# The last 64 columns of the last image computed in two sets of rows instead of two groups of column pairs

## The chip, the cores and the metric

The program runs on the 8 cores of one Trainium2 chip. Every core runs the same instructions on its own two images of a batch of 16; no core waits for another. The metric is the device time in microseconds of the slowest core. The engines of a core work side by side, each through its own list of instructions, and meet only at semaphores: TensorE (PE in the profile), VectorE (DVE), ScalarE (ACT), GpSimd (POOL) and SyncE (SP). SP and ACT also issue DMA transfers, each on a queue of its own.

## The reference

Two layers on `x` of 16 x 64 x 128 x 128 floats. The first is a product of the lowest 20 x 20 modes of a Hartley transform with a weight, back to space, a 9-wide blur over batch, channels, rows and columns, and a mask that zeroes all columns in the middle. The second is what the end of the kernel computes:

```python
    # layer 0: spectral product, blur, mask over the columns
    y = dht_2d(out_ht) / (H * W)
    y = gaussian_smoothing_4d(y)
    x = y * mask
    # layer 1
    out = _bn(x, bn0_g, bn0_b, bn0_m, bn0_v)
    out = _conv3x3(out, w1)
    out = _bn(out, bn1_g, bn1_b, bn1_m, bn1_v)
    out = _prelu(out, prelu1_a)
    out = _conv3x3(out, w2)
    out = _bn(out, bn2_g, bn2_b, bn2_m, bn2_v)
    out = out + x
    out = _prelu(out, prelu2_a)
    return out
```

## The kernel before, in words

Most of the span goes to loading `x`, the transform, the mixing of modes and the first image. This document is about the end: the second (last) image's second convolution, its last sums, and the stores of the result.

The partitions hold 64 channels twice, once for even and once for odd columns, so a unit of work is a column pair `e`. Of the 128 columns those in the middle (36 to 93) are the same value along a row and are filled by copies; the others are computed in nine groups of four pairs, `g` = 0 to 8, per image. `n = 9 * b + g` numbers the groups over both images, so groups 7 and 8 of the last image are n = 16 and n = 17. Their eight pairs are the sixteen columns 20 to 35.

The second 3 x 3 convolution works on two rows at once with a minimal-filtering scheme: four combinations of rows `m` = 0 to 3 are multiplied by prepared weights and recombined. For a group:

1. DVE (`lo`, L862) writes the low part `v_lo` of the operand. `v_hi` comes from ACT (`hi`, L618). These lie in a ring of 12 slots, one per column pair, and slot 12 (`VS`) repeats the first slot of the next turn. For group 8 slot 12 must hold the pair after the last one, which is the wrapped copy that DVE puts there (L980, L981, semaphore `wrapped`).
2. PE (`conv2`) computes products of m = 1, 2 into one bank (12 matmuls of 256 columns, L1189, "part 0"), then those of m = 0, 3 into another (12 matmuls, "part 1") and adds the smoothed input by 4 to 6 matmuls with `rowfun` (L1214, semaphore `conv_full`).
3. ACT copies the bank of m = 1, 2 to `m12` (L629). POOL makes sums and differences of it, `pq` (L396, L397).
4. DVE adds `pq` and the other bank, `y2` (L880), then applies the last activation, `y3` (L890).
5. ACT and DVE put `y3` with its sign into `obuf`, the whole image in SBUF: partitions 0 to 63 are the 64 channels of rows 0 to 63 (half 0), partitions 64 to 127 those of rows 64 to 127 (half 1). In the last four groups ACT writes half 0 (two instructions, L595) and DVE half 1 (two, L916).

For the last group DVE does step 4 in two halves (`last_sums`, L901 and L909), so that ACT may begin with half 0.

An image is stored by 8 DMAs of 512 KB, each 16 rows of one half: 64 partitions of 8 KB. Those of the first image are issued by SP in four pairs (half 0, then half 1) during the second image. Those of the last image wait for the last group's columns: SP issues the four of half 0, ACT the four of half 1. The order of everything is written out by hand in loops `step(b, g, more)` of every engine.

Of the kernel before, what the change touches and what calls it, by code (L numbers as in the profile page):

```python
# [5 lines left out]
ACT = mybir.ActivationFunctionType  # L6
# [120 lines left out]
def conv_seq_kernel(nc, x, wmix, wconv, pcol, prow, fwd, f2tab, cblur, ytab, lift, rowfun, ident, out):  # L127
    with ExitStack() as ctx:
# [60 lines left out]
        v_lo = sb("v_lo", [128, VS + 2, 4, N // 2], F32R)  # L189
        m12 = sb("m12", [128, 4, 2, N // 2])  # L190
        pq = sb("pq", [128, 4, 2, N // 2])
        y2 = sb("y2", [128, 2, 512])
# [113 lines left out]
        def yt_second_part(engine, t):  # L306
            part = slice(4 * t, 4 * t + 4)
            return engine.tensor_tensor(yt_lo[:, part, :], yt[:, part, :], yt_hi[:, part, :].bitcast(F32), ALU.subtract)

        def column_pieces(n, pieces):  # L310
# [19 lines left out]
        def _(sp):  # L330
# [40 lines left out]
        def _(pool):  # L371
# [19 lines left out]
            def sums_and_differences(g):  # L391

                pool.wait_ge(m12_out, g + 1)
                if g > 0:
                    pool.wait_ge(y2_ready, g)
                pool.tensor_tensor(pq[:, :, 0], m12[:, :, 0], m12[:, :, 1], ALU.add)  # L396
                pool.tensor_tensor(pq[:, :, 1], m12[:, :, 0], m12[:, :, 1], ALU.subtract).then_inc(pq_ready, 1)  # L397

# [68 lines left out]
        def _(act):  # L467
# [155 lines left out]
            def step(b, g, more):  # L623
                if g >= 0:
                    act.wait_ge(m12_full, G * b + g + 1)
                    if G * b + g > 0:

                        act.wait_ge(pq_ready, G * b + g)
                    act.activation(m12[:, :, :, :], bank[:, B_BANK, :].rearrange("p (e s h) -> p e s h", e=4, s=2),  # L629
                                   ACT.Copy).then_inc(m12_out, 1)  # L630
                if g + LA < more:
# [49 lines left out]
            for written in cols_out:  # L681
                act.wait_ge(written, G * B)
            for part in range(FILL):
                store_rows(act, B - 1, 1, slice(part * C // FILL, (part + 1) * C // FILL))

        @block.vector
        def _(dve):
# [186 lines left out]
            def sum2(b, g):  # L874

                dve.wait_ge(pq_ready, G * b + g + 1)
                dve.wait_ge(conv_full, G * b + g + 1)
                if G * b + g >= 2:
                    dve.wait_ge(y3_ready, G * b + g - 1)
                dve.tensor_tensor(y2[:, (G * b + g) % 2].rearrange("p (e h s) -> p e s h", e=4, s=2), pq[:, :, :, :],  # L880
                                  bank[:, A_BANK[g % 3], :].rearrange("p (e s h) -> p e s h", e=4, s=2),
                                  ALU.add).then_inc(y2_ready, 1)
# [8 lines left out]

            def last_sums():


                n, g = B * G - 1, G - 1
                dve.wait_ge(pq_ready, n + 1)
                dve.wait_ge(conv_full, n + 1)
                dve.wait_ge(y3_ready, n - 1)
                for half in range(2):
                    part = slice(half * 32, half * 32 + 32)  # L900
                    dve.tensor_tensor(y2[:, n % 2].rearrange("p (e h s) -> p e s h", e=4, s=2)[:, :, :, part], pq[:, :, :, part],  # L901
                                      bank[:, A_BANK[g % 3], :].rearrange("p (e s h) -> p e s h", e=4, s=2)[:, :, :, part],
                                      ALU.add).then_inc(y2_ready, 1)
                for written in cols_out:
                    dve.wait_ge(written, n - 1)
                for half in range(2):
                    dve.wait_ge(y2_ready, n + 1 + half)
                    y, y_out = (t[:, n % 2].rearrange("p (e h) -> p e h", e=4)[:, :, half * 64:half * 64 + 64] for t in (y2, y3))
                    dve.scalar_tensor_tensor(y_out, y, A2, y, ALU.mult, ALU.max).then_inc(y3_ready, 1)  # L909

            def columns(b, g):

                n = G * b + g
                dve.wait_ge(y3_ready, n + 1 + (n == B * G - 1))
                for dst, src, sign in column_pieces(n, SCATTERED_LAST_BY_DVE if n >= EVEN_FROM else SCATTERED_BY_DVE):
                    last = dve.tensor_scalar(dst, src, sign, None, ALU.mult)  # L916
                last.then_inc(cols_out[1], 1)

            def step(b, g, more):
# [13 lines left out]
                if g > 0:  # L933
                    columns(b, g - 1)
                if (b, g) == (B - 1, G - 1):
                    last_sums()
                elif g >= 0:
                    sum2(b, g)
                if g + LA < more:
                    pair_sums(b, g + LA)  # L940
                if g >= 0 and (b, g) != (B - 1, G - 1):
                    final_sum(b, g)
# [33 lines left out]
            for g in range(1, G):  # L976
                if g == G - 2:

# [7 lines left out]
        def _(pe):  # L986
# [192 lines left out]
            def conv2(b, g, more, part):  # L1179
                halves = {m: bank[:, bk, :].rearrange("p (e s h) -> p e s h", e=4, s=2)[:, :, s]  # L1180
                          for m, bk, s in ((0, A_BANK[g % 3], 0), (3, A_BANK[g % 3], 1), (1, B_BANK, 0), (2, B_BANK, 1))}

                def products(ms, t):


                    at = 4 * (g % 3) + t
                    for m in ms:
                        for k, (w, v) in enumerate(((w_hi[1], v_hi), (w_hi[1], v_lo), (w_lo[1], v_hi))):
                            last = pe.matmul(halves[m], w[:, 2 * m + t, :], v[:, at:at + 4, m, :],  # L1189
                                             start=t == 0 and k == 0 and m == ms[0],  # L1190
                                             stop=t == 1 and k == 2 and m == 2)
                    return last

                if part == 1:
# [195 lines left out]
```

## Time and profile before

| | us |
|---|---|
| median of 3 runs (338.19 to 340.49) | 338.52 |
| the profiled execution | 338.85 |
| its span on the slowest core (core 0), first to last instruction | 337.1 |
| spans of the eight cores | 334.4 to 337.1 |

The profile is of core 0 in one execution. Its span is 1.75 us shorter than that execution's own time; the rest lies around the first and the last instruction. A row of the timeline has the start, the duration, the engine, the line, what is written and read, and in brackets the idle time ahead of it with the engine that ended it. A row of the windows gives, for one stretch, the busy time of each engine, the granted clock of PE, the mean busy share of the core's 16 DMA engines and the GB/s that they moved.

### The profile page before, as it was taken

The page shows a single profiled execution, that of the slowest core. Times are in us where ns is not written, and L with a number is a line of the kernel's source. Part 1 is how long each engine was busy: PE and PEld are TensorE (multiplying, and loading weights), DVE is VectorE, ACT ScalarE, POOL GpSimd, SP SyncE. Part 2 cuts the span into 40 slices and gives each one's busy share as a digit, 9 for nine tenths or more (in the row PEclk, how much of TensorE's full clock was granted, in tenths as well). Part 3 has the DMA queues.
Part 4 walks back from the last instruction along what each step waited for, and adds up shares of the span by engine and source line. Part 5 has one row for each costly group of instructions (what it writes and reads, how often), then busy time and mean ns, then how long its engine had stood idle before and what let it go on. Part 6 is the DMA issues. An engine that isn't in the chain of part 4 may idle for free.

```text
span 337.1 us, 6931 instructions; the slowest of 8 cores (334.4 to 337.1 us)
## 1 busy us (share of the span) xinstructions
PE 292.8 (87%) x2328; PEld 280.7 (83%) x2328; DVE 236.5 (70%) x355; ACT 218.1 (65%) x324; POOL 99.0 (29%) x116
## 2 busy tenths in 40 slices
PE   0799999999999898999999999999999998969400
PEld 0799998888999898899998798999999997969400
DVE  0578887788988787656565348998787886776800
ACT  2667765767877667210025568899998999989500
POOL 8000000000000000022685048466564465663300
PEclk9999999999999999999999999999999999968955
DMA  6999999999999999997000000000000005870087
GB/s 148 329 332 337 332 342 339 318 318 336 339 340 336 334 320 323 337 336 259 8 2 2 1 0 2 2 0 4 2 0 0 3 1 126 196 180 0 3 243 255
DMA packets 13546, 59.70 MB, mean 177 GB/s; under 512 B 1740, under 2 KB 2504, under 8 KB 12488
## 3 DMA queue, kind: packets, MB, share of 16 engines
q1 hardware_dynamic: 13192, 57.16, 52.6%
q10 hardware_dynamic: 320, 2.10, 1.9%
q8 instruction: 20, 0.33, 0.4%
q14 instruction: 14, 0.11, 0.1%
HBM read 50.87 MB, written 8.39 MB: 176 GB/s over the span
## 4 chain that ended last, share of the span: by engine, by line
PE 41%; DMA 30%; ACT 10%; DVE 6%; issue 4%; SPq 2%; POOL 1%; ACTq 0%; DVEq 0%; POOLq 0%
DMA ring<-in_x_dram 30%; PE bank L1189 9%; PE bank L1057 7%; PE bank L1139 7%; PE bank L1175 4%; ACT obuf L595 3%; PE bank L1105 3%; PE bank L1040 3%; DVE x_lo L750 3%; ACT x_hi L484 2%; PE bank L1020 2%; PE bank L1214 2%; PE bank L1151 2%; SPq L340 2%; ACT obuf L605 1%
## 5 line engine op out<-in xcount | busy, mean ns | idle before, releaser
L750 DVE TENSOR_TENSOR x_lo<-ring,x_hi 128x1280 fp32r<-128x1280 f32 (+1 forms) x65 | 95.0, 1467 | 18.6 <-ACT x_hi L484 17.8
L484 ACT ACTIVATE x_hi<-ring 128x1280 fp32r<-128x1280 f32 (+1 forms) x65 | 81.6, 1259 | 40.3 <-DMA ring<-in_x_dram 39.9
L1020 PE MATMUL bank<-x_hi,fwd_split 128*80 128x256 f32 x640 | 86.1, 285 | 16.4 <-ACT x_hi L484 16.0
L1020 PEld LDWEIGHTS bank<-x_hi,fwd_split 128*80 128x80 f32 x640 | 77.5, 151 | 20.8 <-issue 20.6
L1189 PE MATMUL bank<-v_hi,w_hi 128*128 128x256 f32 x144 | 43.1, 299 | 5.3 <-ACT v_lo L612 4.5
L302 POOL TENSOR_TENSOR xx<-hbuf 64x40 f32<-64x40 f32 (+1 forms) x8 | 2.7, 337 | 141.6 <-ACT hbuf L495 138.7
L1026 PE MATMUL bank<-x_lo,fwd_split 128*80 128x256 f32 x320 | 44.2, 284 | 0.0
L595 ACT ACTIVATE obuf<-y,coef 64x256 f32<-64x256 f32 (+2 forms) x56 | 38.9, 695 | 3.3 <-DVE y L890 1.6
L1189 PE MATMUL bank<-v_hi,w_lo 128*128 128x256 f32 x144 | 41.1, 285 | 0.0
L1189 PE MATMUL bank<-v_lo,w_hi 128*128 128x256 f32 x144 | 41.0, 285 | 0.0
L1026 PEld LDWEIGHTS bank<-x_lo,fwd_split 128*80 128x80 f32 x320 | 37.3, 148 | 0.0
L1189 PEld LDWEIGHTS bank<-v_hi,w_hi 128*128 128x128 f32 x144 | 28.1, 195 | 6.5 <-issue 6.2
L396 POOL TENSOR_TENSOR pq<-m 128x256 f32<-128x256 f32 x18 | 17.1, 951 | 40.5 <-ACT m L629 39.4
L386 POOL TENSOR_TENSOR v_f<-act_f 128x512 f32<-128x512 f32 x18 | 21.3, 1182 | 24.5 <-DVE act_f L847 24.3
L1189 PEld LDWEIGHTS bank<-v_lo,w_hi 128*128 128x128 f32 x144 | 28.1, 195 | 0.3
L1189 PEld LDWEIGHTS bank<-v_hi,w_lo 128*128 128x128 f32 x144 | 28.0, 194 | 0.0
L862 DVE TENSOR_TENSOR v_lo<-v_f,v_hi 128x1024 fp32r<-128x1024 f32 x18 | 23.5, 1307 | 5.5 <-ACT v_hi L618 4.1
L847 DVE SCALAR_TENSOR_TENSOR act_f<-neg,coef,bank 128x512 f32<-128x512 f32 x18 | 13.4, 743 | 15.0 <-ACT neg L589 15.0
L1057 PE MATMUL bank<-xx,ring 128*128 128x112 f32 x200 | 22.5, 275 | 0.0
L1057 PEld LDWEIGHTS bank<-xx,ring 128*128 128x128 f32 x200 | 22.4, 192 | 0.0
L740 DVE COPY tbuf<-bank 128x160 f32<-128x160 f32 x32 | 14.4, 449 | 10.0 <-PE bank L1000 10.0
L618 ACT ACTIVATE v_hi<-v_f 128x1024 fp32r<-128x1024 f32 x18 | 19.0, 1056 | 2.2 <-PE bank L1214 1.6
(133 smaller groups left out, 500.1 us busy)
## 6 DMA issues: line engine op xcount, KB each, us to landing
ring<-in_x_dram SPq DMA_DIRECT2D x63, 640.0 KB, 16.7
ring<-in_wmix_dram SPq DMA_DIRECT2D x10, 640.0 KB, 19.2
out_dram<-obuf SPq DMA_DIRECT2D x12, 512.0 KB, 5.7
out_dram<-obuf ACTq DMA_DIRECT2D x4, 512.0 KB, 10.9
w_f<-in_wconv_dram SPq DMA_DIRECT2D x1, 768.0 KB
f_sb<-in_f2tab_dram SPq DMA_DIRECT2D x1, 487.0 KB, 18.6
ring<-in_x_dram SPq DMA_DIRECT2D x1, 384.0 KB, 15.7
prow_sb<-in_prow_dram SPq DMA_DIRECT2D x1, 320.0 KB, 17.3
```

The costliest lines, as they stand in the source:

```text
L386: pool.tensor_tensor(v[:, :, 0:4:3, :], a[:, :, 0:N].rearrange("p e (h s) -> p e s h", s=2), a[:, :, 2:2 + N].rearrange("p e (h s) -> p e ...
L396: pool.tensor_tensor(pq[:, :, 0], m12[:, :, 0], m12[:, :, 1], ALU.add)
L484: act.activation(x_hi[:, n % 2, part], ring[:, n % XR, part], ACT.Copy).then_inc(x_hi_ready, 1)
L595: last = act.activation(dst, src, ACT.Copy, scale=sign)
L618: last = act.activation(v_hi[:, at:at + 4], v_f[:, (G * b + j) % AR], ACT.Copy)
L750: dve.tensor_tensor(x_lo[:, n % 2, part], ring[:, n % XR, part], x_hi[:, n % 2, part].bitcast(F32), ALU.subtract).then_inc(x_lo_ready, 1)
L862: last = dve.tensor_tensor(v_lo[:, at:at + 4], v_f[:, n % AR], v_hi[:, at:at + 4].bitcast(F32), ALU.subtract)
L1020: pe.matmul(full, fwd_split[:, t, i * NF:i * NF + BF], x_hi[:, n % 2, i * XW:(i + 1) * XW], start=i + t == 0, stop=False)
L1026: last = pe.matmul(full, fwd_split[:, 0, i * NF:i * NF + BF], x_lo[:, n % 2, i * XW:(i + 1) * XW], start=False, stop=i == BI - 1)
L1057: last = pe.matmul(flat[:, at:at + MIX_WIDE], ring[:, n % XR, m * 128:(m + 1) * 128], xx[cut][:, x_at:x_at + MIX_WIDE], start=True, stop=True)
L1139: last = pe.matmul(bank[:, z_bank(b, n), 0:12 * NP], w[:, 2 * kh + t, :], v[:, 12 * k + t:12 * k + t + 12, :], start=m == 0, stop=m == len ...
L1189: last = pe.matmul(halves[m], w[:, 2 * m + t, :], v[:, at:at + 4, m, :], start=t == 0 and k == 0 and m == ms[0], stop=t == 1 and k == 2 an ...
```

## The change

The eight pairs of groups 7 and 8 are taken together, in two sets of rows. The first set (in the place of n = 16) is rows 0 to 31 of both halves, the second (n = 17) rows 32 to 63 of both. Every matmul, sum and copy has as many elements as before; the shape is 8 pairs by 32 rows-in-a-half instead of 4 by 64. After the first set SP stores rows 0 to 31 of both halves (4 DMAs), after the second SP stores the rest of half 0 (2 DMAs) and ACT the rest of half 1 (2 DMAs).

What goes with it:

- PE's first product of the first set needs the low parts of group 8 (`v_lo_ready` at 18) and `wrapped`. DVE makes the two wrapped copies one group earlier.
- The smoothed input is added by 3 matmuls on the unsplit `rowfun_sb`, 128, 192 and 192 columns, instead of 6 (group 7) or 4 (group 8).
- The last set's sums are made in one piece like all others (2 instructions on DVE instead of 4).

```diff
+            if n >= B * G - 2:
+                part, w0 = n - B * G + 2, 2 * (4 * (G - 2) + 1 - EPAD - 1)
+                for half, par in pieces:
+                    src = y3[par * C:(par + 1) * C, n % 2].rearrange("p (e t h) -> p t e h", e=8, t=2)[:, half]
+                    dst = obuf[half * C:(half + 1) * C, B - 1, part * 32:part * 32 + 32, w0 + par:w0 + par + 15:2]
+                    yield dst.rearrange("p h e -> p e h"), src, SIGN2[par * C:(par + 1) * C]
+                return
...
             sp.wait_ge(last_mid_ready, FILL)
+            for written in cols_out:
+                sp.wait_ge(written, G * B - 1)
+            for part in range(FILL // 2):
+                for t in range(2):
+                    store_rows(sp, B - 1, t, slice(part * C // FILL, (part + 1) * C // FILL))
             sp.wait_ge(cols_out[0], G * B)
-            for part in range(FILL):
+            for part in range(FILL // 2, FILL):
                 store_rows(sp, B - 1, 0, slice(part * C // FILL, (part + 1) * C // FILL))
...
-            for part in range(FILL):
+            for part in range(FILL // 2, FILL):
                 store_rows(act, B - 1, 1, slice(part * C // FILL, (part + 1) * C // FILL))
...
-                if g == G - 2:
+                if g == G - 3:
                     dve.wait_ge(kept, 1)
                     dve.tensor_copy(v_lo[:, VS], v_lo[:, VS + 1])
                     dve.tensor_copy(v_hi[:, VS], v_hi[:, VS + 1]).then_inc(wrapped, 1)
                 step(1, g, G)
...
+                by_rows = G * b + g >= B * G - 2
+                ne, at0 = (8, 4 * ((G - 2) % 3)) if by_rows else (4, 4 * (g % 3))
...
+                            src, dst = v[:, at:at + ne, m, :], halves[m]
+                            if by_rows:
+                                i = 16 * (g - G + 2)
+                                src = src.rearrange("p e (t h) -> p e t h", t=2)[:, :, :, i:i + 16]
+                                dst = dst.rearrange("p e (t h) -> p e t h", t=2)
...
+                    if by_rows:
+                        i = 16 * (g - G + 2)
+                        first, end = 4 * (G - 2), 4 * G
+                        for turn in range(first // 3, end // 3):
+                            n0 = max(first, 3 * turn)
+                            dst = bank[:, A_BANK[g % 3], (n0 - first) * 64:(3 * turn + 3 - first) * 64].rearrange(
+                                "p (e s h) -> p e s h", s=4, h=16)
+                            fun = rowfun_sb[:, n0 - 3 * turn:3, :].rearrange("p e (s h) -> p e s h", s=4)[:, :, :, i:i + 16]
+                            last = pe.matmul(dst, yt[:, turn, :], fun, start=False, stop=turn == end // 3 - 1)
+                        last.then_inc(conv_full, 1)
+                        return
...
                 pe.wait_ge(v_lo_ready, G * b + g + 1)
+                if by_rows:
+                    pe.wait_ge(v_lo_ready, B * G)
+                    pe.wait_ge(wrapped, 1)
```

On DVE, around group 6 of the last image, before. `v_lo` is the low part of group 8, `obuf<-y3` writes columns, `L980` and `L981` are the wrapped copies, `y2` is the first and `y3` the last sum:

```order
L862 TENSOR_TENSOR v_lo<-v_f,v_hi 128x1024 [waits v_hi_ready]
L916 TENSOR_SCALAR obuf<-y3,coef 64x4x64 [waits y3_ready]
L916 TENSOR_SCALAR obuf<-y3,coef 64x4x64
L880 TENSOR_TENSOR y2<-pq,bank 128x4x2x64 [waits pq_ready,conv_full,y3_ready]
L890 SCALAR_TENSOR_TENSOR y3<-y2,pcol_sb 128x512 [waits y2_ready,cols_out_act,cols_out_dve]
L980 COPY v_lo<-v_lo 128x256 [waits kept]
L981 COPY v_hi<-v_hi 128x256
L916 TENSOR_SCALAR obuf<-y3,coef 64x4x64 [waits y3_ready]
```

The same stretch after the change:

```order
L980 COPY v_lo<-v_lo 128x256 [waits kept]
L981 COPY v_hi<-v_hi 128x256
L882 TENSOR_TENSOR v_lo<-v_f,v_hi 128x1024 [waits v_hi_ready]
L918 TENSOR_SCALAR obuf<-y3,coef 64x4x64 [waits y3_ready]
L918 TENSOR_SCALAR obuf<-y3,coef 64x4x64
L901 TENSOR_TENSOR y2<-pq,bank 128x4x2x64 [waits pq_ready,conv_full,y3_ready]
L911 SCALAR_TENSOR_TENSOR y3<-y2,pcol_sb 128x512 [waits y2_ready,cols_out_act,cols_out_dve]
L918 TENSOR_SCALAR obuf<-y3,coef 64x4x64 [waits y3_ready]
```

The two copies moved from behind the last sum of group 6 to ahead of the low part of group 8.

On SP, the stores of the last image and the wait for all of them, before. The first two rows are the first image's last pair:

```order
L326 DMA out_0_dram<-obuf 64x2048 [waits mid_ready]
L326 DMA out_0_dram<-obuf 64x2048
L326 DMA out_0_dram<-obuf 64x2048 [waits last_mid_ready,cols_out_act]
L326 DMA out_0_dram<-obuf 64x2048 x3
L128 UNCONDITIONAL_BRANCH [waits stored0,stored1]
```

And after:

```order
L340 DMA out_0_dram<-obuf 64x2048 [waits mid_ready]
L340 DMA out_0_dram<-obuf 64x2048
L340 DMA out_0_dram<-obuf 64x2048 [waits last_mid_ready,cols_out_act,cols_out_dve]
L340 DMA out_0_dram<-obuf 64x2048 x3
L340 DMA out_0_dram<-obuf 64x2048 [waits cols_out_act]
L340 DMA out_0_dram<-obuf 64x2048
L128 UNCONDITIONAL_BRANCH [waits stored0,stored1]
```

SP has six stores instead of four: four (half 0, 1, 0, 1) behind the first set's columns on both engines, and two of half 0 behind the second set's; ACT has two of half 1 instead of four.

## Rows read from the trace of the kernel before

**Rows 1.** The page's head: span of the slowest core
```profile
span 337.1 us, 6931 instructions; the slowest of 8 cores (334.4 to 337.1 us)
```

**Rows 2.** Timeline, 320 to 338 us: the issue of the last image's stores
```profile
320.23 5.64 SPq L326 DMA_DIRECT2D out_dram<-obuf  x4
320.28 6.41 ACTq L326 DMA_DIRECT2D out_dram<-obuf  x4
```

**Rows 3.** Waits of SP: total us, times, longest
```profile
SPq L368 <- DMA out_dram<-obuf: 10.9, 1, 10.9
```

**Rows 4.** Windows of core 0; last two columns DMA busy share and GB/s
```profile
320.00:321.30 1.30, 0.00 (x0) 0.00 (x0) 0.00 (x0) 0.15 (x1) 0.00 (x0) 0.50 0.00 0
292.30:297.10 4.80, 3.98 (x33) 3.61 (x31) 3.78 (x6) 4.76 (x8) 4.23 (x5) 1.00 0.90 218
321.30:324.00 2.70, 0.00 (x0) 0.00 (x0) 0.00 (x0) 0.00 (x0) 0.00 (x0) 0.50 1.01 212
...
326.00:334.00 8.00, 0.00 (x0) 0.00 (x0) 0.00 (x0) 0.00 (x0) 0.00 (x0) 0.50 0.98 344
334.00:336.50 2.50, 0.00 (x0) 0.00 (x0) 0.00 (x0) 0.00 (x0) 0.00 (x0) 0.50 0.30 125
321.30:336.50 15.20, 0.00 (x0) 0.00 (x0) 0.00 (x0) 0.00 (x0) 0.00 (x0) 0.50 0.88 276
```

**Rows 5.** Timeline of DVE, 306 to 320.5 us
```profile
307.26 1.23 DVE L862 TENSOR_TENSOR v_lo<-v_f,v_hi 128x1024 fp32r<-128x1024 f32 x1 [0.59 <-ACT v_hi L618]
...
311.04 1.19 DVE L890 SCALAR_TENSOR_TENSOR y<-y,pcol_sb 128x512 f32<-128x512 f32 x1 [0.24 <-DVE y L880]
312.16 0.82 DVE L980 CAST v_lo<-v_lo 128x256 fp32r<-128x256 f32 x1
312.90 0.28 DVE L981 CAST v_hi<-v_hi 128x256 fp32r<-128x256 f32 x1
313.22 0.92 DVE L916 TENSOR_SCALAR obuf<-y,coef 64x256 f32<-64x256 f32 x2
314.17 0.69 DVE L880 TENSOR_TENSOR y<-pq,bank 128x512 f32<-128x512 f32 x1
315.10 0.75 DVE L890 SCALAR_TENSOR_TENSOR y<-y,pcol_sb 128x512 f32<-128x512 f32 x1 [0.24 <-DVE y L880]
315.95 1.46 DVE L916 TENSOR_SCALAR obuf<-y,coef 64x256 f32<-64x256 f32 x2
317.45 0.75 DVE L901 TENSOR_TENSOR y<-pq,bank 128x256 f32<-128x256 f32 x2
```

**Rows 6.** Timeline of ACT, 306 to 320.5 us
```profile
314.40 0.60 ACT L629 ACTIVATE m<-bank 128x512 f32<-128x512 f32 x1 [0.58 <-PE bank L1189]
315.94 1.47 ACT L595 ACTIVATE obuf<-y,coef 64x256 f32<-64x256 f32 x2 [0.94 <-DVE y L890]
318.69 1.46 ACT L595 ACTIVATE obuf<-y,coef 64x256 f32<-64x256 f32 x2 [1.28 <-DVE y L909]
```

**Rows 7.** Timeline of POOL, 306 to 320.5 us
```profile
311.64 1.19 POOL L397 TENSOR_TENSOR pq<-m 128x256 f32<-128x256 f32 x1
315.21 1.24 POOL L396 TENSOR_TENSOR pq<-m 128x256 f32<-128x256 f32 x1 [2.38 <-ACT m L629]
316.41 0.77 POOL L397 TENSOR_TENSOR pq<-m 128x256 f32<-128x256 f32 x1
```

**Rows 8.** Timeline of PE: lift; group 7's first and thirtieth matmul; wait and end of 8
```profile
292.20 1.06 PE L1175 MATMUL bank<-lift_sb,zt 126*128 126x128 f32 x8
...
308.34 0.36 PE L1189 MATMUL bank<-v_hi,w_hi 128*128 128x256 f32 x1
...
311.76 0.28 PE L1214 MATMUL bank<-rowfun_lo,yt_hi 126*128 126x256 f32 x1
...
313.33 0.35 PE L1189 MATMUL bank<-v_hi,w_hi 128*128 128x256 f32 x1 [0.58 <-DVE v_hi L981]
...
316.03 0.34 PE L1214 MATMUL bank<-rowfun_lo,yt_hi 126*128 126x384 f32 x1
```

More of the change, by code:

```diff
@@ L189, in conv_seq_kernel @@
         v_lo = sb("v_lo", [128, VS + 2, 4, N // 2], F32R)
-        m12 = sb("m12", [128, 4, 2, N // 2])
-        pq = sb("pq", [128, 4, 2, N // 2])
+        m12 = sb("m12", [128, 512])
+        pq = sb("pq", [128, 512])
         y2 = sb("y2", [128, 2, 512])
@@ L308, in yt_second_part, with pair_part @@
             return engine.tensor_tensor(yt_lo[:, part, :], yt[:, part, :], yt_hi[:, part, :].bitcast(F32), ALU.subtract)
+        def pair_part(t, ne, s=None):
+            v = t[:, :].rearrange("p (e s h) -> p e s h", e=ne, s=2)
+            return v if s is None else v[:, :, s]
         def column_pieces(n, pieces):
+            if n >= B * G - 2:
[5 more added lines that the diff above has]
+                return
             b, g = n // G, n % G
@@ L395, in sums_and_differences @@
                     pool.wait_ge(y2_ready, g)
-                pool.tensor_tensor(pq[:, :, 0], m12[:, :, 0], m12[:, :, 1], ALU.add)
-                pool.tensor_tensor(pq[:, :, 1], m12[:, :, 0], m12[:, :, 1], ALU.subtract).then_inc(pq_ready, 1)
+                ne = 8 if g >= B * G - 2 else 4
+                m1, m2 = (pair_part(m12, ne, s) for s in range(2))
+                pool.tensor_tensor(pair_part(pq, ne, 0), m1, m2, ALU.add)
+                pool.tensor_tensor(pair_part(pq, ne, 1), m1, m2, ALU.subtract).then_inc(pq_ready, 1)
             pool.wait_ge(zeroed, 1)
@@ L628, in step @@
                         act.wait_ge(pq_ready, G * b + g)
-                    act.activation(m12[:, :, :, :], bank[:, B_BANK, :].rearrange("p (e s h) -> p e s h", e=4, s=2),
-                                   ACT.Copy).then_inc(m12_out, 1)
+                    act.activation(m12[:, :], bank[:, B_BANK, :], ACT.Copy).then_inc(m12_out, 1)
                 if g + LA < more:
@@ L879, in sum2 @@
                     dve.wait_ge(y3_ready, G * b + g - 1)
-                dve.tensor_tensor(y2[:, (G * b + g) % 2].rearrange("p (e h s) -> p e s h", e=4, s=2), pq[:, :, :, :],
-                                  bank[:, A_BANK[g % 3], :].rearrange("p (e s h) -> p e s h", e=4, s=2),
+                ne = 8 if G * b + g >= B * G - 2 else 4
+                dve.tensor_tensor(y2[:, (G * b + g) % 2].rearrange("p (e h s) -> p e s h", e=ne, s=2), pair_part(pq, ne),
+                                  bank[:, A_BANK[g % 3], :].rearrange("p (e s h) -> p e s h", e=ne, s=2),
                                   ALU.add).then_inc(y2_ready, 1)
@@ L890, in final_sum @@
                 dve.scalar_tensor_tensor(y3[:, n % 2], y2[:, n % 2], A2, y2[:, n % 2], ALU.mult, ALU.max).then_inc(y3_ready, 1)
[L892 to L909, printed above, removed]
             def columns(b, g):
                 n = G * b + g
-                dve.wait_ge(y3_ready, n + 1 + (n == B * G - 1))
+                dve.wait_ge(y3_ready, n + 1)
                 for dst, src, sign in column_pieces(n, SCATTERED_LAST_BY_DVE if n >= EVEN_FROM else SCATTERED_BY_DVE):
@@ L934, in step @@
                     columns(b, g - 1)
-                if (b, g) == (B - 1, G - 1):
-                    last_sums()
-                elif g >= 0:
+                if g >= 0:
                     sum2(b, g)
@@ L940, in step @@
                     pair_sums(b, g + LA)
-                if g >= 0 and (b, g) != (B - 1, G - 1):
+                if g >= 0:
                     final_sum(b, g)
@@ L1179, in conv2 @@
             def conv2(b, g, more, part):
-                halves = {m: bank[:, bk, :].rearrange("p (e s h) -> p e s h", e=4, s=2)[:, :, s]
+                by_rows = G * b + g >= B * G - 2
+                ne, at0 = (8, 4 * ((G - 2) % 3)) if by_rows else (4, 4 * (g % 3))
+                halves = {m: bank[:, bk, :].rearrange("p (e s h) -> p e s h", e=ne, s=2)[:, :, s]
                           for m, bk, s in ((0, A_BANK[g % 3], 0), (3, A_BANK[g % 3], 1), (1, B_BANK, 0), (2, B_BANK, 1))}
                 def products(ms, t):
-                    at = 4 * (g % 3) + t
+                    at = at0 + t
                     for m in ms:
                         for k, (w, v) in enumerate(((w_hi[1], v_hi), (w_hi[1], v_lo), (w_lo[1], v_hi))):
-                            last = pe.matmul(halves[m], w[:, 2 * m + t, :], v[:, at:at + 4, m, :],
+                            src, dst = v[:, at:at + ne, m, :], halves[m]
[3 more added lines that the diff above has]
+                                dst = dst.rearrange("p e (t h) -> p e t h", t=2)
+                            last = pe.matmul(dst, w[:, 2 * m + t, :], src,
                                              start=t == 0 and k == 0 and m == ms[0],
```

## The prediction

> **What bounds the kernel now.** The change touches only the last 30 us, so I read the end of the slowest core backwards. First the issues of the stores: SP begins at 320.23, ACT at 320.28 [rows 2], and nothing runs on any compute engine after that. SP is through with its four at 325.87 and then waits 10.9 us for data to land, until 336.8 [rows 3], and the span ends at 337.1 [rows 1]. So 17 us are a pure drain of 8 x 512 KB = 4.19 MB, and the end moves with two things: when a store may be issued, and how fast the 16 DMA engines move the rest.
>
> Next the rates [rows 4]. No byte moves until 321.3, 1.1 us after the issue. Then the engines are fully busy (share 1.01) but move 212 GB/s while only SP's first store, half 0, is in work; later, with half 0 on SP's queue and half 1 on ACT's, an equally full share (0.98) moves 344. The first image's pairs, half 0 and then half 1 on one queue, give 218 over a whole pair. The mean of the drain is 276. The reader should see that a busy engine is worth 212 to 344 GB/s, depending on which stores share the engines.
>
> Last the computation ahead [rows 5 to 8]. It is a chain over DVE, POOL and ACT, not over PE: PE waits 0.58 us for the wrapped copy in group 8 and has ended at 316.4, 3.8 us before the first store.
>
> **The change part by part.** I follow core 0 and give new start times.
>
> *The wrapped copies, earlier.* DVE idles 0.59 us ahead of the low part of group 8 [rows 5]. Two copies cost 2 x 0.28 = 0.56 us when POOL is silent; the row of 0.82 ran beside POOL's `pq` [rows 7]. POOL waits for ACT at that time, so I take 0.56 and, with the gaps, lose 0.05 us (bounds: 0, and 0.5 if they take the 1.1 that they take now). Behind group 6's last sum, where they stood, 1.0 us goes: columns of group 6 start at 312.25 instead of 313.22. The first of their two instructions then runs beside POOL, which I price at 0.73, half of the 1.46 pair, so they end at 313.4.
>
> *PE, first set.* It needs group 8's low part, which ends at 308.5 [rows 5], where it began at 308.34 [rows 8]: 0.2 us late. It has as many matmul columns as before, 24 x 256. Its 3 `rowfun` matmuls stream 512 unsplit columns; the lift row has 4 unsplit matmuls of 128 in 1.06 us. The first and the thirtieth matmul of group 7 start 3.42 us apart, 0.118 each, so the six that are replaced take 0.71 [rows 8]. With 0.3 us more, `conv_full` comes at 312.6 instead of 312.04 [rows 8]. DVE is free only at 313.4, so all of this is covered with 0.8 us to spare. The two new waits on PE hold back only what is behind them in that set.
>
> *First set's sums.* At 313.4 instead of 314.17: 0.69, a gap of 0.24, 0.75, so `y3` at 315.1 (now 315.85) [rows 5]. Columns on both engines 1.47 us [rows 6]: done at 316.7. **SP may issue at 316.8**, 3.4 us before the 320.23 of today. If one unlisted cost takes 0.3 us it is 317.1.
>
> *Second set.* PE begins at 312.4 and no longer waits 0.58 us inside; `m12` can be copied at 313.9 instead of 314.40 [rows 6]; POOL's two instructions take 2.0 us [rows 7] and end at 316.6. PE's end stays near 316.3. DVE comes from the columns at 316.7, so the last sum is 316.75 to 317.45, `y3` at 318.45. ACT's columns, which begin 318.55 now that the halves are not made separately, take 1.46: **ACT and SP may issue the rest at 320.05**. The unsplit sum costs 0.5 us here (today ACT starts 1.24 us after 317.45, then 1.8) and the earlier chain pays for it.
>
> *The drain.* First byte at 316.8 + 1.1 = 317.9, against 321.3. Until ACT's stores can reach the engines, 320.05 + 1.1 = 321.2, only SP's queue works, 3.3 us at 218 GB/s: 0.72 MB. Of the 3.47 MB left, ACT's queue holds 1.05 and SP's 2.42. In the shared stretch 2 x 1.05 = 2.1 MB move. Its rate is not in the trace: SP's queue is then alternately on half 0 and half 1 while ACT's is always on half 1. For opposite halves the row is 344, for the same half 212; I take the middle, 278, which is 7.6 us, to 328.8. What is then left is SP's alone, 1.37 MB, nearly all half 0: at 212 it takes 6.5 us, to 335.3. Landing 0.3 later, 335.6, against 336.8. SP's issues don't limit this: four took 5.64 us [rows 2], so the fifth is issued by 323, when the first four, 9.6 us at 218, are still queued.
>
> Sum: -1.2 us on the landing. On the profiled time 338.85 - 1.2 = 337.65; that execution is 0.33 above the median, so **337.3**. Of the 3.4 us by which the first byte comes earlier, 2.2 are given back by a drain that goes from 15.2 to 17.4 us.
>
> The same 212 against 344 is what the Trainium skill, SBUF — State Buffer, "Door 1: The DMA port swizzle", says of a transfer from 64 partitions: it reaches half of the ports. The trace agrees in that half 0 alone gives 212 at a full share.
>
> **The rivals.**
>
> *A. The queues fill each other's gaps.* The shared stretch goes at 344 although half of SP's stores there are of ACT's half, because engines drift apart in the queue. For it: the single-queue pair already gives 218, not less, with a change of half inside, and 344 holds over 8 us without any order between the engines. Then 321.2 + 6.1 + 1.37 MB at 218 = 6.3 gives 333.6, landing 333.9: 335.6 us. Its far end is a drain as long as today's, 15.2 us from 317.9: 333.4, or 335.1 us, a gain of 3.4.
>
> *B. One queue's pace throughout: slower.* The drain goes at 212 to 218 all through, since the four early stores leave SP's queue with six and ACT's with two, and where both have work they are on the same half. 4.19 MB at 216 is 19.4 us: 317.9 + 19.4 + 0.3 = 337.6 against 336.8, 0.8 us late: 339.3. It decides where the mean rate of the new drain falls under 4.19 MB in 18.6 us, 225 GB/s. Against it: SP's third store is of half 0 and shares the engines with ACT's half 1.
>
> The Trainium skill has a rule for B: SBUF — State Buffer, "Can I just issue two DMAs to hit both halves?", says that two concurrent DMAs on opposite halves serialize, at 6% more than one. By that rule the new drain would run at about 231 GB/s by estimate, 18.2 us, which gives 338.1. The trace of before speaks against the rule, 344 against 212, and that is why B is not my forecast.
>
> *C. Short pieces slow the matmuls.* The operand is now read in pieces of 16 numbers instead of 64, and the sum written in pieces of 32. No row has such a matmul. Lower bound nothing; upper bound twice the 0.118 us from start to start, 24 x 0.118 = 2.8 us per set. Then `conv_full` of the first set is at 315.4, 2.0 past the 313.4 at which DVE is free, and SP issues at 318.8; the second set ends 5.6 us later on PE, at 321.9, and is issued at 325.2. The drain starts at 319.9, moves 1.40 MB by 326.3 at 218, 2.1 MB at 278 and 0.69 MB at 212, to 337.2, landing 337.5: 0.7 us late, 339.2. I take nothing, because the number of columns is what the equal durations of L1189 go by; the same pieces in `m12`, `pq`, `y2` and the columns cost nothing by the same argument.
>
> *D. It doesn't do what it says.* SP's early stores would have to wait for something late. They wait for the fills, which ACT has behind it before its copy at 314.40 [rows 6], and for the first set's columns; I give this no chance of its own.
>
> **How the numbers follow.** Forecast (336.4 to 338.2) 0.50; A 0.25; B 0.15; C 0.10. Under 335.1 there is only A's far end with some luck in the compute chain; above 341.9 only C at more than its bound. The range takes in A's end and C with some more: 335.0 to 339.9, leaving out about 0.15. A change of 1%, 3.4 us, is about what a measurement of this kernel can tell from none. Faster by over 1%: 0.12. Within 1%: 0.82. Slower by over 1%: 0.06.
>
> **What would show it.** In the profile of the changed kernel: SP's first store of the last image 3.4 us earlier (against the low part of group 8), with ACT's at about the old place; the DMA share full from then on, GB/s at 212 to 218 before ACT's stores, between 212 and 344 in the middle, and 212 in the last 6 us; a drain of 17.4 us. A: a drain under 16. B: over 18.6. C: matmuls of L1198 in the last two sets more than 0.12 us apart. The prediction is wrong if PE's clock falls in these sets, or if the early stores slow the engines' own reads.

## The result, and the profile after

| | before | after |
|---|---|---|
| median of 22 runs each, us | 338.6 | 337.52 |
| lowest and highest | 337.14 to 360.16 | 336.74 to 339.98 |
| ratio, 95% interval | | 0.9969 (0.9955 to 0.9984) |

By the ratio the changed kernel is 1.05 us faster, where 1.2 was forecast. One execution of before at 360.16 us was disturbed and is not in the ratio.

The profiled execution of the changed kernel took 339.81 us, and its core 0 spans 338.3 us, more than before [rows 1]. This is hardly the change's doing, as the other seven cores do not show it. The low part of group 8 starts 2.5 us later on that core than in [rows 5], and the idle time ahead of it is 1.33 us on ACT; the other seven span 334.0 to 335.7 us. So every time below is given from the start of that row, which is the last point both kernels reach with the same work. Before it is 307.26, after 309.76.

DVE after the change, 308 to 322 us (start, duration, engine, line, operation, count, idle time ahead and who ended it):

```profile
308.14 0.29 DVE L981 CAST v_hi<-v_hi 128x256 fp32r<-128x256 f32 x1
309.76 1.23 DVE L882 TENSOR_TENSOR v_lo<-v_f,v_hi 128x1024 fp32r<-128x1024 f32 x1 [1.33 <-ACT v_hi L639]
...
312.61 0.69 DVE L901 TENSOR_TENSOR y<-pq,bank 128x512 f32<-128x512 f32 x1
313.54 0.75 DVE L911 SCALAR_TENSOR_TENSOR y<-y,pcol_sb 128x512 f32<-128x512 f32 x1 [0.24 <-DVE y L901]
314.40 1.50 DVE L918 TENSOR_SCALAR obuf<-y,coef 64x256 f32<-64x256 f32 x2
316.22 0.69 DVE L901 TENSOR_TENSOR y<-pq,bank 128x512 f32<-128x512 f32 x1 [0.32 <-issue]
317.15 0.75 DVE L911 SCALAR_TENSOR_TENSOR y<-y,pcol_sb 128x512 f32<-128x512 f32 x1 [0.24 <-DVE y L901]
318.01 1.48 DVE L918 TENSOR_SCALAR obuf<-y,coef 64x256 f32<-64x256 f32 x2
319.52 0.69 DVE L901 TENSOR_TENSOR y<-pq,bank 128x512 f32<-128x512 f32 x1
320.44 0.75 DVE L911 SCALAR_TENSOR_TENSOR y<-y,pcol_sb 128x512 f32<-128x512 f32 x1 [0.24 <-DVE y L901]
321.30 0.89 DVE L918 TENSOR_SCALAR obuf<-y,coef 64x256 f32<-64x256 f32 x2
```

The copies are ahead of the low part, at 0.29 us each. Three sums then follow each other, group 6's, the first set's and the second's, with 3.6 and 3.3 us between their starts. The last is done in one piece.

ACT, which copies `m12` and writes half 0's columns, and at last issues two stores:

```profile
316.98 0.60 ACT L650 ACTIVATE m<-bank 128x512 f32<-128x512 f32 x1 [0.80 <-PE bank L1198]
318.00 1.48 ACT L616 ACTIVATE obuf<-y,coef 64x256 f32<-64x256 f32 x2 [0.42 <-DVE y L911]
321.29 1.46 ACT L616 ACTIVATE obuf<-y,coef 64x256 f32<-64x256 f32 x2 [1.81 <-DVE y L911]
322.88 2.21 ACTq L340 DMA_DIRECT2D out_dram<-obuf  x2
```

SP's issues, which answer to [rows 2]:

```profile
319.61 10.08 SPq L340 DMA_DIRECT2D out_dram<-obuf  x6
```

From the row of `v_lo`, SP issues its first store at +9.85, where before it was 320.23 - 307.26 = +12.97: 3.12 us earlier. ACT's first late store comes at 322.88, +13.12, against +13.02: 0.1 later.

SP's waits answer to [rows 3] (total us, times, longest). The 4.7 is for the first set's columns; the last wait for data has shrunk from 10.9 to 8.2, because SP is busy issuing for 10 us:

```profile
SPq L387 <- DMA out_dram<-obuf: 8.2, 1, 8.2
SPq L379 <- ACT obuf L616: 4.7, 1, 4.7
```

The drain answers to [rows 4] (after the count of each engine: PE's granted clock, DMA busy share, GB/s):

```profile
320.70:325.30 4.60, 0.00 (x0) 0.00 (x0) 1.37 (x3) 1.45 (x2) 0.00 (x0) 0.62 1.06 246
325.30:327.70 2.40, 0.00 (x0) 0.00 (x0) 0.00 (x0) 0.00 (x0) 0.00 (x0) 0.50 0.93 341
327.70:332.10 4.40, 0.00 (x0) 0.00 (x0) 0.00 (x0) 0.00 (x0) 0.00 (x0) 0.50 0.99 227
332.10:334.10 2.00, 0.00 (x0) 0.00 (x0) 0.00 (x0) 0.00 (x0) 0.00 (x0) 0.50 1.05 356
334.10:337.70 3.60, 0.00 (x0) 0.00 (x0) 0.00 (x0) 0.00 (x0) 0.00 (x0) 0.50 0.53 148
320.70:337.70 17.00, 0.00 (x0) 0.00 (x0) 1.37 (x3) 1.45 (x2) 0.00 (x0) 0.53 0.91 247
```

The drain takes 17.0 us where it took 15.2. Two of its stretches run at 341 and 356 GB/s, which is the old rate of two opposite halves, and three are slower. SP's fourth store (half 1) is in work beside ACT's (half 1) in the stretch of 227. At the end only SP's last two stores, both half 0, are left, and the engines run dry one after the other.

### The profile page after: what moved, and what is told of

Read it like the earlier page. It is cut to its first block, busy times and chain, and to the rows that moved or that the text cites. A ratio compares the mean times of both kernels' runs of the same rounds, so it can differ in the third digit from the quotient of the medians.

```text
span 338.3 us, 6936 instructions; the slowest of 8 cores (334.0 to 338.3 us)
## 1 busy us (share of the span) xinstructions
PE 294.0 (87%) x2329; PEld 281.6 (83%) x2329; DVE 236.8 (70%) x353; ACT 218.2 (64%) x324; POOL 98.0 (29%) x116
## 3 DMA queue, kind: packets, MB, share of 16 engines
q10 hardware_dynamic: 160, 1.05, 1.1%
## 4 chain that ended last, share of the span: by engine, by line
PE 41%; DMA 31%; ACT 10%; DVE 7%; issue 4%; SPq 2%; POOL 1%; ACTq 0%; DVEq 0%; POOLq 0%
DMA ring<-in_x_dram 31%; PE bank L1198 9%; PE bank L1057 7%; PE bank L1139 7%; PE bank L1175 4%; ACT obuf L616 3%; PE bank L1040 3%; DVE x_lo L770 3%; PE bank L1105 3%; PE bank L1020 3%; ACT x_hi L505 2%; PE bank L1234 2%; PE bank L1151 2%; ACT obuf L626 1%; SPq L354 1%
## 5 line engine op out<-in xcount | busy, mean ns | idle before, releaser
L1020 PE MATMUL bank<-x_hi,fwd_split 128*80 128x256 f32 x640 | 87.5, 287 | 17.0 <-ACT x_hi L505 16.4
L1020 PEld LDWEIGHTS bank<-x_hi,fwd_split 128*80 128x80 f32 x640 | 78.3, 152 | 21.7 <-issue 21.5
```

What stands on the lines that cost most here:

```text
L1020: pe.matmul(full, fwd_split[:, t, i * NF:i * NF + BF], x_hi[:, n % 2, i * XW:(i + 1) * XW], start=i + t == 0, stop=False)
```

## The experiments

Each was timed in turn with the kernel before, 5 to 12 executions. The table gives three things that add up. "Issue" is the first store's issue, from the start of group 8's low part; "to last byte" is from there to the last packet of a store; both are means of the eight cores, worked out from each core's records of instructions and packets. "End" is their sum against that of before.

| kernel | ratio to before (95%) | issue | to last byte | end against before |
|---|---|---|---|---|
| before | 1 | 12.96 | 15.62 | 0 |
| after | 0.9969 (0.9955 to 0.9984) | 9.86 | 17.94 | -0.8 |
| e1_act_early | 0.9902 (0.9887 to 0.9916) | 9.81 | 15.52 | -3.3 |
| e2_no_early | 1.0015 (1.0003 to 1.0026) | 13.26 | 15.76 | +0.4 |
| e3_one_queue | 1.0004 (0.9992 to 1.0017) | 13.03 | 15.71 | +0.2 |
| e4_copies_early | 0.9982 (0.9971 to 0.9994) | 12.61 | 15.64 | -0.3 |
| f1_sp_all | 0.9897 (0.9865 to 0.9929) | 9.86 | 15.72 | -3.0 |
| f2_halves_apart | 1.0146 (1.0121 to 1.0172) | 13.03 | 21.06 | +5.5 |
| f3_same_half | 1.0104 (1.0081 to 1.0126) | 13.02 | 19.47 | +3.9 |
| f4_small_first | 0.9862 (0.9834 to 0.9889) | 9.94 | 14.87 | -3.8 |
| g1_swap_end | 0.9936 (0.9913 to 0.9960) | 10.00 | 16.87 | -1.7 |

1% is 3.4 us, so the last column and the ratio agree within 1 us in each row: what these kernels differ by lies in the issue and in the drain. In e2, f4 and g1 one core each issued late (at 14.55, 10.92 and 11.00), which is in the means; the other seven issued at 13.06 to 13.11, 9.80 and 9.86.

**e1_act_early: the changed kernel, with half 1's early stores on ACT.**

```diff
-            for written in cols_out:
-                sp.wait_ge(written, G * B - 1)
+            sp.wait_ge(cols_out[0], G * B - 1)
             for part in range(FILL // 2):
-                for t in range(2):
-                    store_rows(sp, B - 1, t, slice(part * C // FILL, (part + 1) * C // FILL))
+                store_rows(sp, B - 1, 0, slice(part * C // FILL, (part + 1) * C // FILL))
...
+                if G * b + g == G * B - 1:
+                    act.wait_ge(last_mid_ready, FILL)
+                    for written in cols_out:
+                        act.wait_ge(written, G * B - 1)
+                    for part in range(FILL // 2):
+                        store_rows(act, B - 1, 1, slice(part * C // FILL, (part + 1) * C // FILL))
```

> The changed kernel, but the four early stores are divided as before: SP issues the two of half 0, ACT (between its columns of the first set and of the second) the two of half 1. Theory X (the drain is as fast as the halves in work allow: 212 to 218 GB/s where all engines read one half, 344 where they read both): the first byte stays 3.1 us earlier than before and the drain goes back from 16.9 to about 15.1 us, so the landing is 3.0 us earlier than before: ratio to before 0.991. Theory Y (the row sets cost compute time and that eats the gain): no better than the changed kernel, 0.997. Theory Z (the rate depends on how many queues have work, whatever the halves): as X here.

It gave 334.99 us, 0.9902. Windows of its core 0: SP's queue alone, then both queues, then the whole drain:

```profile
316.84:319.45 2.61, 0.00 (x0) 0.00 (x0) 1.39 (x3) 1.45 (x2) 0.00 (x0) 1.00 0.98 198
319.45:323.60 4.15, 0.00 (x0) 0.00 (x0) 0.00 (x0) 0.00 (x0) 0.00 (x0) 0.59 1.04 326
...
316.84:331.54 14.70, 0.00 (x0) 0.00 (x0) 1.39 (x3) 1.45 (x2) 0.00 (x0) 0.61 0.91 285
```

The issue is where the changed kernel has it, and the drain is back to that of before. So nearly all of the 3.1 us can be kept; the changed kernel loses them in the drain and nowhere else.

**e2_no_early: the changed kernel, all stores issued at the end as before.** The early loop on SP is taken out, and both late loops run over all four parts:

```diff
-            for part in range(FILL // 2, FILL):
+            for part in range(FILL):
                 store_rows(sp, B - 1, 0, slice(part * C // FILL, (part + 1) * C // FILL))
```

> The changed kernel's computation in two sets of rows, but all stores issued as before: SP's four of half 0 and ACT's four of half 1 after the last set. X: the last set is ready 0.1 us later than in the kernel before (13.12 us after the low part of group 8 instead of 13.02), the drain is 15.1 us: ratio 1.000, within 0.5 us. Y: the row sets cost 1 us or more, ratio 1.003 or above.

339.11 us, 1.0015, 0.5 us slower than before. The computation in sets of rows by itself brings nothing; it issues 0.1 us later on seven cores (13.1), and 14.55 on one. What the change gains comes from the early stores.

**e3_one_queue: the kernel before, its eight stores all on SP, half 0 and half 1 in turn.**

```diff
             for part in range(FILL):
-                store_rows(sp, B - 1, 0, slice(part * C // FILL, (part + 1) * C // FILL))
+                for t in range(2):
+                    store_rows(sp, B - 1, t, slice(part * C // FILL, (part + 1) * C // FILL))
```

ACT's loop is taken out, and SP waits for both engines' columns.

> The kernel before, but SP issues all eight stores of the last image, half 0 and half 1 in turn; ACT none. X: one queue in turn gives 218 GB/s as in the first image's pairs, drain 19.3 us instead of 15.1: 4.1 us slower, ratio 1.012. If the halves drift apart on one queue too, 280 GB/s or more and under 1 us slower. Z: as X.

338.61 us, 1.0004: the main expectation missed by some 4 us, and its alternative, halves that drift apart, came. Core 0, the first two stores, the rest, the whole:

```profile
319.50:324.30 4.80, 0.00 (x0) 0.00 (x0) 0.00 (x0) 0.00 (x0) 0.00 (x0) 0.50 1.05 253
324.30:334.10 9.80, 0.00 (x0) 0.00 (x0) 0.00 (x0) 0.00 (x0) 0.00 (x0) 0.50 0.91 304
319.50:334.10 14.60, 0.00 (x0) 0.00 (x0) 0.00 (x0) 0.00 (x0) 0.00 (x0) 0.50 0.95 287
```

By its packets the stores end at 322.3, 324.3, 326.3, 328.0, 329.6, 331.1, 332.6 and 334.1: the first takes 2.8 us, the next two 2.0 each, the last four 6.15 together, which is 2.1 MB / 6.15 us = 341 GB/s. The window over all but the last of these four agrees:

```profile
328.00:332.60 4.60, 0.00 (x0) 0.00 (x0) 0.00 (x0) 0.00 (x0) 0.00 (x0) 0.50 1.01 347
```

So one queue with the halves in turn needs about four stores to get there. The likeliest reading is that the 16 engines drift apart in the queue until some are at half 0 while others are at half 1. The packets fit it: the engines end the first store within 0.2 us of each other, the second within 0.6, and those from the third on within 1.0 to 1.4, nearly the 1.5 us that a store then takes. The first image's pair, from which I had 218 for a single queue, is only the beginning of such a row: it took 4.8 us for 1.05 MB, and so did the first two stores here; the 253 of the first window is higher because some engines have already begun the third.

**e4_copies_early: the kernel before, the wrapped copies one group earlier.**

```diff
-                if g == G - 2:
+                if g == G - 3:
```

> The kernel before with the one edit that the wrapped copies are made one group earlier. My sum put 0.75 us of the chain on DVE there: the stores are issued 0.7 us earlier, ratio 0.998. Rival: POOL or PE is next at once and the gain is under 0.2 us, ratio 1.000.

337.9 us, 0.9982 (0.9971 to 0.9994), issue 0.35 us earlier. The step of the prediction "the wrapped copies, earlier" holds as a gain by itself, of about a third of its 1.0 us at the last store. DVE waits for neither PE nor POOL behind it; what goes is lost in DVE's own instructions, which now run beside POOL. Group 7's last sum took 0.75 us in [rows 5] and here

```profile
314.68 1.26 DVE L890 SCALAR_TENSOR_TENSOR y<-y,pcol_sb 128x512 f32<-128x512 f32 x1 [0.24 <-DVE y L880]
```

**f1_sp_all: the changed kernel, all eight stores on SP.** Early stores as in the changed kernel, the four late ones half 0, 1, 0, 1 on SP too, ACT none. After e3 two causes stood for the long drain: six stores on one queue against two on the other, or the halves.

```diff
             for part in range(FILL // 2, FILL):
-                store_rows(sp, B - 1, 0, slice(part * C // FILL, (part + 1) * C // FILL))
+                for t in range(2):
+                    store_rows(sp, B - 1, t, slice(part * C // FILL, (part + 1) * C // FILL))
```

> The changed kernel, but SP issues all eight stores of the last image: four after the first set as there, and the last four (half 0, 1, 0, 1) after the second set; ACT none. The run with one queue drained in 14.6 us, so a single queue that alternates is not slow. Theory X2 (the drain is slow only while all the work left is of one half; in the changed kernel that is the end, SP's two stores of half 0 alone after ACT's two of half 1): drain 14.7 us from a first byte 3.1 us earlier, ratio to before 0.991. Theory W (SP's queue holds too many stores; the imbalance between the queues is the loss): with eight on SP as slow as the changed kernel or slower, drain 16.9 us or more, ratio 0.997.

335.3 us, 0.9897. Core 0, the whole drain:

```profile
317.75:332.35 14.60, 0.00 (x0) 0.00 (x0) 1.37 (x3) 1.45 (x2) 0.00 (x0) 0.55 0.95 287
```

This has the worst imbalance there can be, eight against none, and is 2.4 us better than six against two. The split over the queues is not what costs. The Trainium skill, DMA: Bandwidth & Descriptors, "Issuing engines are not separate DMA queues", says that DMAs of all issuing engines run on the same 16 DMA engines and interleave, so that a second issuer saves only issue time. The runs agree as far as the amount goes: 15.7 us to the last byte from one queue (e3, f1), 15.5 to 15.6 from two (before, e1).

**f2_halves_apart: the kernel before, all on SP, four of half 0 and then four of half 1.**

```diff
-            for part in range(FILL):
-                store_rows(sp, B - 1, 0, slice(part * C // FILL, (part + 1) * C // FILL))
+            for t in range(2):
+                for part in range(FILL):
+                    store_rows(sp, B - 1, t, slice(part * C // FILL, (part + 1) * C // FILL))
```

> The kernel before with all eight stores on SP, the four of half 0 first and then the four of half 1. X2: at any time all engines read one half, 212 GB/s throughout, drain 19.5 us against 14.6 us for the same eight stores in turn: ratio 1.013 to 1.015. If the halves don't matter, as the stores in turn: 1.000.

344.03 us, 1.0146. Core 0, the first four stores, the last four, the whole:

```profile
320.20:330.50 10.30, 0.00 (x0) 0.00 (x0) 0.00 (x0) 0.00 (x0) 0.00 (x0) 0.50 1.00 212
330.50:340.10 9.60, 0.00 (x0) 0.00 (x0) 0.00 (x0) 0.00 (x0) 0.00 (x0) 0.50 0.94 207
320.20:340.10 19.90, 0.00 (x0) 0.00 (x0) 0.00 (x0) 0.00 (x0) 0.00 (x0) 0.50 0.97 209
```

The same eight stores on the same queue as in e3, in another order: 19.9 us against 14.6. While all engines are at one half they give 207 to 212 GB/s at a share of 0.94 to 1.00. The mix of halves costs the time by itself. What the runs don't separate is what "half" stands for: a store of half 0 reads partitions 0 to 63 and always writes rows 0 to 63 of every channel, one of half 1 the others, so it could be the partitions read or the addresses written.

**f3_same_half: the kernel before, both queues with half 0, 1, 0, 1, of other rows.**

```diff
-                store_rows(sp, B - 1, 0, slice(part * C // FILL, (part + 1) * C // FILL))
+                store_rows(sp, B - 1, part % 2, slice(part * C // FILL, (part + 1) * C // FILL))
...
-                store_rows(act, B - 1, 1, slice(part * C // FILL, (part + 1) * C // FILL))
+                q = part ^ 1
+                store_rows(act, B - 1, part % 2, slice(q * C // FILL, (q + 1) * C // FILL))
```

> The kernel before with four stores on each of SP and ACT, both queues in the order half 0, 1, 0, 1 (different rows). X2 with engines that drift apart in a queue, as in the run with one queue: slow at the start, then 340 GB/s, drain 15 to 16 us, ratio 1.000 to 1.003. If the two queues hold the engines on the same half: drain 19 us, ratio 1.012.

342.22 us, 1.0104, against 1.000 to 1.003 for free drift. Core 0, from ACT's first byte to SP's last:

```profile
321.50:337.00 15.50, 0.00 (x0) 0.00 (x0) 0.00 (x0) 0.00 (x0) 0.00 (x0) 0.50 0.94 235
```

Its beginning, and its last 5 us with full queues:

```profile
321.50:324.50 3.00, 0.00 (x0) 0.00 (x0) 0.00 (x0) 0.00 (x0) 0.00 (x0) 0.50 1.00 218
330.00:335.00 5.00, 0.00 (x0) 0.00 (x0) 0.00 (x0) 0.00 (x0) 0.00 (x0) 0.50 1.01 259
```

The alternative of the expectation came. The rate rises here too, but only from 218 to 259 GB/s, where one queue with the halves in turn reached 341 in the same time. The engines do drift apart, by 1.2, 2.0 and 2.9 us at SP's second, third and fourth store, but beside another queue a store takes 4 to 6 us, so most of them are still at the same half. The changed kernel has such a stretch from 327.7 to 332.1, with half 1 on both queues, at 227.

**f4_small_first: e1 with the first store of each queue cut into two of 8 rows.** In e1 ACT's stores were issued 0.05 us after SP's, and their first byte came 2.6 us after.

```diff
-            for part in range(FILL // 2):
-                store_rows(sp, B - 1, 0, slice(part * C // FILL, (part + 1) * C // FILL))
+            for rows in (slice(0, 8), slice(8, 16), slice(16, 32)):
+                store_rows(sp, B - 1, 0, rows)
```

The same on ACT, with half 1.

> The run with ACT's early stores, but the first store of SP and of ACT is cut into two of 8 rows each (64 partitions of 4 KB). In the uncut run ACT's first byte comes 2.6 us after SP's, when SP's first store is done on the engines. If an engine finishes one queue's store before it takes the other's, ACT's first byte comes 1.3 us after SP's and the drain is 0.6 us shorter: ratio to before 0.988. If the 2.6 us are ACT's own delay, no change: 0.990. More stores might also cost 0.3 us of issue.

334.05 us, 0.9862, the fastest of all. Core 0, SP alone, both, the whole:

```profile
315.64:316.94 1.30, 0.00 (x0) 0.00 (x0) 1.18 (x3) 0.00 (x0) 0.00 (x0) 0.70 1.01 205
316.94:319.00 2.06, 0.00 (x0) 0.00 (x0) 0.22 (x1) 0.48 (x1) 0.00 (x0) 0.50 0.99 328
...
315.64:329.69 14.05, 0.00 (x0) 0.00 (x0) 1.40 (x3) 1.45 (x2) 0.00 (x0) 0.52 0.91 299
```

ACT's first byte now comes 1.3 us behind SP's: half the first store, half the wait. ACT pays with its third issue, and writes its columns of the second set late:

```profile
314.58 3.84 ACTq L340 DMA_DIRECT2D out_dram<-obuf  x3
318.52 1.46 ACT L614 ACTIVATE obuf<-y,coef 64x256 f32<-64x256 f32 x2 [4.07 <-issue]
```

That costs nothing visible: the engines' share is 1.03 at 344 GB/s from 319.0 to 322.0, until the next stores are there.

**g1_swap_end: the changed kernel, six and two stores, the late halves exchanged.** SP's last two are half 0 and half 1, ACT's half 1 and half 0.

```diff
-                store_rows(sp, B - 1, 0, slice(part * C // FILL, (part + 1) * C // FILL))
+                store_rows(sp, B - 1, part % 2, slice(part * C // FILL, (part + 1) * C // FILL))
...
-                store_rows(act, B - 1, 1, slice(part * C // FILL, (part + 1) * C // FILL))
+                store_rows(act, B - 1, 1 - part % 2, slice(part * C // FILL, (part + 1) * C // FILL))
```

> The changed kernel with only the halves of the late stores exchanged: SP's last two are half 0 and half 1 (of rows 32 to 47 and 48 to 63), ACT's last two half 1 and half 0. SP still has six stores and ACT two. X2 (only the mix of halves matters): SP's queue ends with one store of each half instead of two of half 0, so at most one store, 0.5 MB, is moved at one half's pace at the end; drain 15.2 us instead of 16.9, ratio to before 0.992. W (six against two is the loss): as the changed kernel, 0.997.

336.53 us, 0.9936. Core 0:

```profile
321.70:324.50 2.80, 0.00 (x0) 0.00 (x0) 0.00 (x0) 0.00 (x0) 0.00 (x0) 0.50 0.98 348
324.50:326.20 1.70, 0.00 (x0) 0.00 (x0) 0.00 (x0) 0.00 (x0) 0.00 (x0) 0.50 0.98 231
326.20:329.70 3.50, 0.00 (x0) 0.00 (x0) 0.00 (x0) 0.00 (x0) 0.00 (x0) 0.50 1.00 309
```

With the queues as uneven as in the changed kernel, exchanging two halves gives back 1.1 of the 2.4 us by which the changed kernel's drain is longer than e1's. The expected 0.992 lies in the interval, but the drain was to be 15.2 us and is 16.1 on core 0. The slow stretch is 1.7 us long instead of 4.4. It is still there, since SP's fourth store and ACT's first are still both of half 1. What the last 1.3 us consist of was not taken apart further; they lie in that stretch and in the end, where SP is alone.

## Why the prediction was right, and where its steps were not

**The wrapped copies.** 0.58 us for two, predicted 0.56. Group 6's columns begin at 314.40, +4.64, against +5.96 in [rows 5] and +4.99 predicted. The 0.35 us more have a cause I had not priced: the last sum of group 6 took 0.75 us, not 1.19. Before, POOL's `pq` began 0.09 us ahead of that sum; after, it began 0.44 us into it:

```profile
310.95 0.74 POOL L396 TENSOR_TENSOR pq<-m 128x256 f32<-128x256 f32 x1 [1.12 <-DVE y L880]
...
313.98 0.90 POOL L417 TENSOR_TENSOR pq<-m 128x256 f32<-128x256 f32 x1 [1.66 <-ACT m L650]
```

The columns lost it again: both of their instructions, not one, ran beside POOL and took 1.50 us, not 1.15. They end at 315.90, +6.14, which is the predicted 313.4 to the hundredth; two errors cancelled there. On its own the step is worth what e4 shows: 0.35 us at the issue, 0.6 (0.2 to 1.0) in the median.

**PE, first set, and rival C.** `rowfun` is 3 matmuls a set; unsplit ones show as two each, as the lift does in [rows 8]. The first set's took 1.04 us, as forecast from that row, and so did the second's. Here are the first set's first matmul and its `rowfun`:

```profile
311.34 0.36 PE L1198 MATMUL bank<-v_hi,w_hi 128*128 128x256 f32 x1 [1.60 <-DVE v_lo L882]
...
314.31 1.04 PE L1224 MATMUL bank<-rowfun_sb,yt 126*128 126x128 f32 x6
```

The mean of one matmul on shorter pieces was 284 to 294 ns, against 276 to 287 before, and the 24 of a set took 2.97 us by their starts in the first set and 3.09 in the second, 0.124 and 0.129 each against 0.118. To the letter this meets C's sign, "more than 0.12 us apart", which was set too low; but the price is 0.15 and 0.26 us a set where C had up to 2.8, so C as the thing that decides is refuted. PE's set began at +1.58, 0.35 us behind the low part's end, and ended at 315.35, +5.59, where +5.34 was forecast: late by 0.25, and still covered, as DVE was busy with columns until 315.90. POOL's `pq` was ready at 315.6 too. The sum nevertheless starts at 316.22, +6.46 instead of +6.14. The 0.32 us ahead of it stand as "issue" in its row, on all eight cores alike: the profile shows nothing that DVE waited for, and their cause stays open.

**The issue.** +9.85 on all cores, predicted +9.54; 3.1 us earlier, not 3.4. The text had named this case ("if one unlisted cost takes 0.3 us"). What was missing is the 0.32 us of "issue" ahead of the first set's sum. The second set is issued at +13.12, predicted +12.79: 0.3 late, as DVE goes on from there without a wait.

**The drain, as a total.** 17.0 us against 17.4. Rival B needed over 18.6 us or a mean under 225 GB/s, and it was 247; A needed under 16. Neither came. D neither. PE's granted clock was 1.00 in both sets (311.3 to 314.3 and 315.05 to 318.1), and ACT's last columns took 1.46 us beside the early stores, as in [rows 6], so the two signs of being wrong didn't come either.

**The drain, term by term.** Here the reasoning failed, though its sum did not. That the total came within 0.4 us is luck:

| term | predicted | measured on core 0 |
|---|---|---|
| SP's queue alone | 3.3 us at 218 | 4.6 us at 246 |
| both queues | 7.6 us at 278, 2.1 MB | 8.8 us at 341, 227, 356, 2.5 MB |
| SP's queue alone, at the end | 6.5 us at 212, 1.37 MB | 3.6 us at 148, 0.53 MB |

The step that failed is "only SP's queue works, 3.3 us at 218". It took the pace of the first image's pair for the pace of a queue. That pair had nothing queued behind it; e3 and f1 show that a queue with the halves in turn goes faster the longer it runs. It also let ACT's bytes come 1.1 us after their issue; they came at 325.3, 2.4 us after 322.88, because the engines were in the middle of SP's store. [rows 2] and [rows 4] had shown as much: ACT's first store was issued at 320.28, and the engines stayed at one half's pace, 212, until 324.0, 3.7 us later. Both left less for the end than I had. In the shared stretch the middle, 278, was close to the measured mean of 2.53 MB / 8.8 us = 287, and f3 shows the bad end of it, 218 to 259. The end was dearer by the GB, as the engines finish at different times (share 0.53), and there was less of it. Measured less predicted, the terms are +1.3, +1.2 and -2.9 us, and they cancel to -0.4.

**The net.** Issue 3.1 earlier and drain 1.8 longer is 1.3 us on core 0. Over all cores it is 0.8 (the table). The median moved by 1.05, which is between. The cores don't gain alike: from issue to last byte the even cores took 16.2 us before and the odd ones 15.0, after all took 17.8 to 18.0. So the even cores, which were the late ones, gain 1.35 and the odd ones 0.2. My sum was made on core 0, an even one, and the slowest core is what counts.

**The rules.** "Door 1: The DMA port swizzle" of SBUF — State Buffer, quoted in the prediction from the Trainium skill, is borne out by f2: 207 to 212 GB/s for one half at a share of 0.94 to 1.00. That the partitions read are the cause, and not the rows written, rests on that section and not on a run. The rule that the Trainium skill has for rival B, SBUF — State Buffer, "Can I just issue two DMAs to hit both halves?" (6% more than a single one), did not hold in any run in which the two queues had opposite halves: 326 GB/s in e1 and 328 in f4, against 198 and 205 with one store alone.

## What to carry to other kernels

Count bytes in flight by half of the partitions, not by queue: in these runs stores of 64 partitions moved at 210 GB/s when all engines were at the same half and at 340 when both halves were evenly in work. Whoever brings stores forward should bring forward both halves, one on each queue or in turn on one, and keep the mix to the last store; otherwise the time gained at the issue is given back in the drain, here 2.3 of 3.1 us over all cores. And a rate that is read from the first two transfers of a queue is its starting rate.

## What was not expected of the hardware

- One queue with the halves in turn reaches 341 GB/s after about four stores (e3), the rate of two queues on opposite halves [rows 4]. Two queues in step only get from 218 to 259 (f3). That engines drift apart is read from when they end each store; what makes them drift was not shown.
- An engine works off what it has of one queue's store before it takes the other queue's: the second queue's first byte came 2.6 us after the first's for stores of 16 rows (e1) and 1.3 us for 8 rows (f4).
- With opposite halves on two queues the time from issue to last byte differs by core, 16.2 us on the even cores and 15.0 on the odd ones before, 15.9 and 15.2 in e1. With all stores on one queue all cores take 15.7 (e3, f1). It was not looked into further.
- A version that beats both kernels: f4_small_first, 334.05 us, 0.9862 (0.9834 to 0.9889), by the ratios 4.7 us under before and 3.6 under the changed kernel.
